# Batches pipelined over their border, and the third guess placed behind the third tile of probabilities

## The chip, the core and the metric

The kernel runs on 1 core of a Trainium2 chip. A core has five engines that run beside each other: TensorE (PE: matmuls, with their weight loads listed as PEld), VectorE (DVE), ScalarE (ACT), GpSimd (POOL) and SyncE (SP, which issues the DMAs here). Each runs its own instructions in order; semaphores order the engines among each other. The metric is the device time of one execution in microseconds, as the median of several runs.

## What is computed

Eight batches of 1024 rows of 256 numbers go through two attention blocks, each with a residual:

```
x = x + attn1(layernorm(x))       # 16 heads of 64, 4 heads of keys, RoPE, causal,
                                  # only the 64 largest scores of a row are kept
x = x + ffn(layernorm(x))         # 16 heads of 16 over q = x@Wq, k = x@Wk, v = x@Wv
                                  # softmax over the queries, z = out @ Wo,
                                  # z = l2norm(z) @ Wff, z = gelu(l2norm(z))
```

```
topk_vals, _ = jax.lax.top_k(scores, TOP_K)
threshold = topk_vals[..., -1:]
scores = jnp.where(scores < threshold, NEG_INF, scores)
weights = jax.nn.softmax(scores, axis=-1)
```

The threshold of a row is found by guesses: a first one from mean and variance, two corrected by counting how many scores lie above the guess before, and then the 16 largest values below the third guess (the window), from which the 64th is chosen.

## The kernel before

The loop over the batches (`Fori(0, B)`, on every engine) holds one whole batch. A batch begins with the load of x, `layer_norm(x_in, ...)`, the turning of xn into xnT (`turn_sequence` on PE, `take_turned` on ACT), and the projections and rotations of the first group of keys and queries. Then come the heads. Each head j has 8 row tiles i of 128 rows and (i + 1) * 128 columns. The heads overlap in a software pipeline that is written out by hand for each engine; in iteration j

- DVE (L1213 to L1266) finishes the variances of head j, searches the windows of head j-1 (`take_window`, tile by tile behind POOL), makes the first and second guess of head j, chooses the thresholds of head j-1 (`choose`), makes the third guess of head j with the limit for POOL, and then, tile by tile, the probabilities of head j-1 between the scores of head j+1 that it takes over from PE. `take_flags` and `search_again` redo the rows whose window missed.
- ACT counts with `Sign` and a running sum three times per head (`count(j, 0..2)`, L716), copies PE's turned probabilities of head j-2 (`take_some`, L735) between the first two, and makes the exponentials of head j-1 behind the second (`exponentials1`, L723).
- POOL removes the scores above the limit (`take_off`, two instructions for each tile, L890 and L893) and adds the rotated halves (`add_ropes`).
- PE makes the flags of head j-1, the scores of head j+1, and then turns the probabilities of head j-1 and multiplies them with v, tile by tile with ACT's copies between (`turn_probs` L516, `values` L529). In the gaps it projects the next group's q, k and v (`project_early`), and every fourth head the output (`project_out`, taken by DVE in `add_out`).

"Head j" below means this iteration j. Behind the heads come the second layer norm, the split of q and k into bf16 parts that go through DRAM, the second attention (four chunks of 32 tiles, L626, L639, L804, L1297), and then the tail: output projection with Wo (L662), norm (L820, L823, L1306 to L1312), turning (L443), Wff (L673), norm again, GELU (L836), residual on POOL (L920), and the store (L428). Two score buffers in PSUM, two buffers for turned tiles and two for rotations are used in a fixed order; the lists `S_USES`, `T_USES` and `R_USES` give each use its number, and a use waits until the one before it in its buffer is freed.

The order around the third guess is, on DVE:

```
if j >= 1:
    thr_at = choose(j - 1)
...
if j < HEADS:
    third_guess(j)
if j > GH and j % GH == 2:
    add_out(j // GH - 1)
if j >= 1:
    take_flags(j - 1)
if j >= 2:
    take_out(j - 2)
```

## Time and profile before

| | |
|---|---|
| Time, median of 3 runs (lowest, highest) | 9783.87 us (9742.09, 9823.52) |
| Profiled execution: own time, span | 9723.28 us, 9721.5 us |
| PE busy | 6382.0 us (66%) |
| DVE busy | 7453.1 us (77%) |
| ACT busy | 5431.5 us (56%) |
| POOL busy | 4247.0 us (44%) |
| Mean granted clock of TensorE | 0.790 |
| DMA | 198.41 MB, mean 20 GB/s |

The busy shares are means over stages that have different limits, so the tables of single stretches say more. A row of the order of time gives the start, the length, engine, line, operation, what is written from what, and in brackets how long the engine was idle before it and what ended that. "issue" means that nothing which the profile shows was waited for.

### The profile page before, as it was taken

How to read it: one execution, taken by the hardware profiler on the slowest of the kernel's cores; microseconds unless marked ns; L12 is line 12 of the kernel's file. 1: busy time of each engine (PE TensorE's matmuls, PEld its weight loads, DVE VectorE, ACT ScalarE, POOL GpSimd, SP SyncE). 2: the span in 40 equal slices, each digit the busy share in tenths (PEclk: the TensorE clock that was granted, in tenths of full speed). 3: DMA queues.
4: the chain of work that ended last, by engine and by line, in shares of the span. 5: the costliest groups of instructions: out<-in, count | busy, mean ns of one | idle time of the engine just before them, and what ended most of it. 6: DMA issues, size and time to landing. Idle time of an engine off the chain costs nothing. (4 is left out here: it accounts for less than half of the span.)

```text
span 9721.5 us, 117814 instructions
## 1 busy us (share of the span) xinstructions
PE 6382.0 (66%) x30080; PEld 3898.8 (40%) x30080; DVE 7453.1 (77%) x17236; ACT 5431.5 (56%) x11120; POOL 4247.0 (44%) x2383
## 2 busy tenths in 40 slices
PE   5675756567567675666757757575675776756667
PEld 3454234352344523444235542353433444234442
DVE  6887768877588776888758877587875887768876
ACT  3555646456456564555645656464564565645656
POOL 4564046550456504555036650454513665045640
PEclk7777978779778797777877879777787787977778
DMA  0000100001000010000100001000010000100001
GB/s 25 5 6 2 70 18 5 5 2 70 18 5 6 2 70 18 5 5 2 70 18 5 6 2 70 18 6 5 2 70 18 6 6 2 70 18 5 6 15 61
DMA packets 99505, 198.41 MB, mean 20 GB/s; under 512 B 7552, under 2 KB 24320, under 8 KB 98560
## 3 DMA queue, kind: packets, MB, share of 16 engines
q1 hardware_dynamic: 98688, 189.50, 5.5%
q8 instruction: 270, 4.42, 0.2%
q14 instruction: 547, 4.48, 0.1%
HBM read 113.98 MB, written 75.50 MB: 19 GB/s over the span
## 5 line engine op out<-in xcount | busy, mean ns | idle before, releaser
L890 POOL TENSOR_SCALAR big<-big,limit 128x256 f32<-128x256 f32 (+6 forms) x896 | 2359.5, 2633 | 2135.4 <-DVE limit L1101 2135.4
L716 ACT ACTIVATE sign<-big,guess 128x256 bf16<-128x256 f32 (+6 forms) x2688 | 2185.3, 816 | 463.2 <-DVE guess L1048 268.3
L496 PE MATMUL banks<-kT,qT 128*128 128x512 f32 (+3 forms) x3072 | 1499.9, 620 | 901.2 <-DVE firsts L993 553.8
L529 PE MATMUL banks<-v,probT 128*128 128x64 f32 x9216 | 1369.1, 305 | 703.3 <-ACT probT L735 703.3
L529 PEld LDWEIGHTS banks<-v,probT 128*128 128x128 f32 x9216 | 1346.6, 227 | 772.4 <-ACT probT L735 528.4
L893 POOL TENSOR_TENSOR big<-big 128x256 f32<-128x256 f32 (+6 forms) x896 | 1445.7, 1613 | 74.8
L1297 DVE TENSOR_REDUCE nmax<-banks 128x1 f32<-128x1024 f32 x1024 | 1216.3, 1215 | 210.5 <-PE banks L626 203.0
L804 ACT ACTIVATE big<-banks,nmax 128x1024 f32<-128x1024 f32 x1024 | 1128.6, 1113 | 237.9 <-PE banks L639 189.1
L496 PEld LDWEIGHTS banks<-kT,qT 128*128 128x128 f32 x3072 | 616.2, 233 | 1516.3 <-DVE firsts L993 616.0
L735 ACT ACTIVATE probT<-banks 128x512 f32<-128x512 f32 (+3 forms) x1536 | 687.4, 486 | 899.2 <-PE banks L516 898.0
L752 ACT ACTIVATE spread<-mean_var 128x7 f32<-128x7 f32 x128 | 26.6, 208 | 1964.0 <-DVEq L1035 1964.0
L1178 DVE SCALAR_TENSOR_TENSOR big<-big,thr 128x128 f32<-128x128 f32 (+7 forms) x1024 | 977.8, 962 | 91.8 <-ACT big L723 47.4
L456 PE MATMUL banks<-xnT,w 128*128 128x512 f32 x1536 | 820.0, 696 | 317.6 <-DVE big L988 310.3
L913 POOL TENSOR_TENSOR vscaled<-big,rinv 128x64 f32<-128x64 f32 x256 | 75.2, 294 | 1941.6 <-DVE rinv L1292 1941.6
L516 PE MATMUL banks<-ident,big 128*128 128x128 f32 x4608 | 851.7, 329 | 68.5 <-DVE big L1178 68.5
L1109 DVE MAX8 window<-big 128x8 f32<-128x256 f32 (+6 forms) x896 | 732.5, 818 | 174.4 <-POOL big L893 125.3
L626 PE MATMUL banks<-big 128*128 128x512 bf16 x2048 | 651.5, 409 | 315.2 <-ACT big L804 239.6
L988 DVE TENSOR_SCALAR_CACHE_REDUCE big<-banks 128x128 f32<-128x128 f32 (+7 forms) x1024 | 769.9, 752 | 105.7 <-PE banks L499 99.3
L1113 DVE MAX8 window<-big 128x8 f32<-128x256 f32 (+6 forms) x896 | 741.9, 828 | 30.9
L516 PEld LDWEIGHTS banks<-ident,big 128*128 128x128 f32 x4608 | 701.5, 187 | 112.1 <-DVE big L1178 90.2
L1111 DVE MATCH_REPLACE8 big<-window,big 128x256 f32<-128x256 f32 (+6 forms) x896 | 725.1, 809 | 0.0
L723 ACT ACTIVATE big<-big,nbias 128x128 f32<-128x128 f32 (+7 forms) x1024 | 695.5, 762 | 1.4
(129 smaller groups left out, 7864.2 us busy)
## 6 DMA issues: line engine op xcount, KB each, us to landing
big<-q_stack SPq DMA_DIRECT2D x128, 256.0 KB
big<-k_stack SPq DMA_DIRECT2D x128, 256.0 KB
w<-in_w SPq DMA_DIRECT2D x32, 832.0 KB, 4.5
q_stack<-big SPq DMA_DIRECT2D x64, 256.0 KB, 2.5
k_stack<-big SPq DMA_DIRECT2D x64, 256.0 KB, 3.0
q_stack<-rope SPq DMA_DIRECT2D x64, 256.0 KB, 5.8
k_stack<-work SPq DMA_DIRECT2D x40, 256.0 KB, 7.2
x_in<-in_x SPq DMA_DIRECT2D x8, 1024.0 KB, 7.8
```

The lines of the kernel that those rows point to most:

```text
L456: last = nc.tensor.matmul(score[s_slot(*use)][:, m * HALF:(m + 1) * HALF], w1[:, c, w:w + P], xnT[:, c, n * HALF:(n + 1) * HALF], start=(c ...
L496: nc.tensor.matmul(score[s_slot(*use)][:, a:e], qT[:, h // 2, i * P:(i + 1) * P], kT[:, h % 2, a:e], start=True, stop=(e < n))
L516: last = nc.tensor.transpose(turn[t_slot(*use)][:, (m % 4) * P:(m % 4 + 1) * P], tile(expo, i)[:, m * P:(m + 1) * P], ident[:, :])
L529: last = nc.tensor.matmul(pv[j % 2][:, i * DH:(i + 1) * DH], probT[:, i % 2, m, :], v1[:, j // GH % 2, m, :], start=(m == 0), stop=(m == i))
L716: nc.scalar.activation(sign[:, n % 2, 0:(i + 1) * P], xs(j, i), ACT.Sign, bias=guess[:, j % 2, m, i:i + 1], accum_out=signs[:, j % 2, m, i ...
L804: nc.scalar.activation(exp2[:, t % EXPS, :], score2[t % RING2][:, :], ACT.Exp, bias=nmax2[:, t:t + 1], accum_out=sum2[:, t:t + 1]).then_in ...
L890: nc.gpsimd.tensor_scalar(tile(rest, i), xs(j, i), limit[:, j % 2, i:i + 1], REMOVED, ALU.is_gt, ALU.mult).then_inc(over_ready, 1)
L893: nc.gpsimd.tensor_tensor(tile(rest, i), tile(rest, i), xs(j, i), ALU.add).then_inc(z_done, 1)
L988: op = nc.vector.tensor_scalar(xs(j, i), score[s_slot(*use)][:, 0:(i + 1) * P], 1.0, None, ALU.mult, ALU.max, accum_out=rowmax[:, j % 2, i ...
L1113: nc.vector.max(window[:, i - FIRST, 8:16], r).then_inc(topz_done, 1)
L1178: nc.vector.scalar_tensor_tensor(out=tile(expo, i), in0=xs(j, i), scalar=thr[:, j % 2, i:i + 1], in1=tile(expo, i), op0=ALU.is_ge, op1=ALU ...
L1297: nc.vector.tensor_reduce(nmax2[:, t:t + 1], score2[t % RING2][:, :], AX.X, ALU.max, negate=True).then_inc(nmax2_ready, 1)
```

## The change

The loop's cut moves. A head part is written as `heads(turn, batch, js)` with the iterations `FORE` (0 to 5) and `AFT` (6 to 17). Ahead of the loop stand the first norm, the first projections and `FORE` of batch 0; the loop runs 7 times and holds `AFT` of a batch, its second block without the tail, and `FORE` of the next batch; behind it stand `AFT`, the second block and the tail of the last batch. The class `Order` numbers the uses of the buffers over this cut.

Two pieces of work move into the heads of a neighbouring batch. The next batch's x is loaded after head 5, its statistics are taken on DVE in head 11, xn is written in head 12, turned on PE at the end of iteration 12 and copied on ACT in head 13; its first q, k and v are projected in iterations 13 to 15 as a fifth group, and rotated in heads 14 to 16. The tail of the batch before moves into heads 0 to 5: output projection on PE behind the scores of head 1, copies to SBUF on ACT in head 1, squares, norm and scaling in heads 1 and 2, turning at the end of iteration 2 with ACT's copies in head 3, Wff on PE in iteration 3 with copies in head 4, squares, norm, GELU, residual and store in heads 4 and 5. z, zn and the output share xn's buffer, znT lies in `shared`, and the second xnT in probT's. The results of Wo and Wff are both copied to SBUF now; before, the second norm and the GELU read PSUM.

Apart from that, `third_guess(j)` for j of 1 and more moves from behind `choose` to behind `probabilities(j - 1, 2)`.

```diff
+SPLIT = 6
+LAST_AT = 3
+GUESS_AT = 2
+NORM_AT = 12
...
+FORE, AFT = range(SPLIT), range(SPLIT, HEADS + 2)
...
+S_ORDER = Order(INTRO + FIRSTS + over(FORE, slot_scores),
+                over(AFT, slot_scores) + MIDDLE,
+                FIRSTS + over(FORE, slot_scores, True, True),
+                over(AFT, slot_scores, False) + MIDDLE + TAIL2)
...
+        znT = shared[:, 2:4, :]
+        z = xn
+        squares = sb("squares", [P, ST, D], BF16)
+        xnT2 = probT[:, :, :, :].rearrange("p a t q -> p (a t q)").rearrange("p (c s) -> p c s", c=DC)
...
+            with sp.Fori(0, B - 1) as b:
+                load_x(b + 1)
+                weights(Turn("loop", b, True), b, True)
+                stack(b)
+                first_weights(Turn("loop", b, False), b + 1)
+                store(b)
...
+                if not t.aft:
+                    scores(0)
+                for j in js:
                     if 1 <= j <= HEADS:
                         flags(j - 1)
                     if j + 1 < HEADS:
                         scores(j + 1)
+                    if j == 0 and before:
+                        before_out()
                     if 1 <= j <= HEADS:
                         turn_probs(j - 1, 0)
                         turn_probs(j - 1, 1)
                     project_early(j)
+                    if j == LAST_AT and before:
+                        before_last()
                     if 1 <= j <= HEADS:
                         values(j - 1, 0)
                         for i in range(2, ST):
                             turn_probs(j - 1, i)
                             values(j - 1, i - 1)
                         values(j - 1, ST - 1)
+                    if j == NORM_AT and t.part != "end":
+                        turn_norm1(t)
+                    if j == LAST_AT - 1 and before:
+                        before_turned()
                     if j > GH and j % GH == 1:
...
+                pe.wait_ge(exp2_ready, (b + 1) * (NCH * TILES2) + EXP0)
+
+            first = Turn("pre", 0, False)
+            turn_norm1(first)
+            heads(first, -1, "intro")
+            heads(first, 0, FORE)
+            with pe.Fori(0, B - 1) as b:
+                heads(Turn("loop", b, True), b, AFT)
+                second(Turn("loop", b, True), b)
+                heads(Turn("loop", b, False), b + 1, FORE)
+            final = Turn("end", B - 1, True)
+            heads(final, B - 1, AFT)
+            second(final, B - 1)
+            heads(Turn("end", B - 1, False), B, "out")
...
+                def before_copied(name, before):
+                    for n in range(2):
+                        use = (name, n)
+                        act.wait_ge(filled, s_use(t, *use) + 1)
+                        nc.scalar.activation(z[:, n * (ST // 2):(n + 1) * (ST // 2), :],
+                                             score[s_slot(t, *use)][:, :].rearrange("p (s d) -> p s d", d=D),
+                                             ACT.Copy).then_inc(z_ready, 1)
+                        act.wait_ge(z_ready, (b - 1) * 4 + (before + n + 1))
+                        act.sem_inc(freed[s_slot(t, *use)], 1)
+
+                def before_squares(m):
+                    for st in range(ST):
+                        if m == 1:
+                            act.wait_ge(l2_sum, (b - 1) * (2 * ST) + (st + 1))
+                        nc.scalar.activation(squares[:, st, :], z[:, st, :], ACT.Square,
+                                             accum_out=ss[:, m, st:st + 1]).then_inc(l2_sum, 1)
+
+                def before_norm(m):
+                    act.wait_ge(l2_sum, (b - 1) * (2 * ST) + (m + 1) * ST)
+                    nc.scalar.activation(nrm[:, m, :], ss[:, m, :], ACT.Sqrt).then_inc(l2_sqrt, 1)
+
+                def before_gelu():
+                    act.wait_ge(l2_step, (b - 1) * 4 + 4)
+                    for st in range(ST):
+                        nc.scalar.activation(z[:, st, :], z[:, st, :], ACT.Gelu,
+                                             scale=rnrm[:, 1, st:st + 1]).then_inc(gelu_ready, 1)
...
+                        if j == NORM_AT and t.part != "end":
+                            deviation(t, "norm1")
+                        if j == 2 and before:
+                            before_norm(0)
+                        if j == LAST_AT + 2 and before:
+                            before_norm(1)
                         count(j, 0)
+                    if j == 1 and before:
+                        before_copied("out2", 0)
                     if j >= 2:
                         take_some(j - 2, range(2))
-                    if j % GH == 0 and j < HEADS:
+                    if j >= GH and j % GH == 0 and (j < HEADS or t.part != "end"):
                         take_v(j // GH)
+                    if j == LAST_AT + 1 and before:
+                        before_copied("last", 2)
                     if j >= 2:
                         take_some(j - 2, range(2, ST))
+                    if j == LAST_AT and before:
+                        take_turned(znT, t, "last", znT_ready)
+                    if j == NORM_AT + 1 and t.part != "end":
+                        take_turned(xnT, t, "norm1", xnT_ready)
                     if j < HEADS:
                         count(j, 1)
                     if j > GH and j % GH == 2:
                         take_o1(j // GH - 1)
+                    if j == LAST_AT + 2 and before:
+                        before_gelu()
                     if 1 <= j <= HEADS:
                         exponentials1(j - 1)
+                    if j == 1 and before:
+                        before_squares(0)
+                    if j == LAST_AT + 1 and before:
+                        before_squares(1)
                     if j < HEADS:
                         count(j, 2)
...
+                    if j == LAST_AT + 2:
+                        if before:
+                            before_added()
+                        take_x()
...
+                def before_inverse(m):
+                    dve.wait_ge(l2_sqrt, (b - 1) * 2 + (m + 1))
+                    nc.vector.tensor_scalar(nmx[:, m, :], nrm[:, m, :], L2_EPS, None, ALU.max).then_inc(l2_step, 1)
+                    dve.wait_ge(l2_step, (b - 1) * 4 + (2 * m + 1))
+                    nc.vector.reciprocal(rnrm[:, m, :], nmx[:, m, :]).then_inc(l2_step, 1)
+                    if m == 0:
+                        dve.wait_ge(l2_step, (b - 1) * 4 + 2)
+                        for st in range(ST):
+                            nc.vector.tensor_scalar(z[:, st, :], z[:, st, :], rnrm[:, 0, st:st + 1], None,
+                                                    ALU.mult).then_inc(zn_ready, 1)
...
+                    if j == 2 and before:
+                        before_inverse(0)
+                    if j == LAST_AT + 2 and before:
+                        before_inverse(1)
+                    if j == NORM_AT and t.part != "end":
+                        dve.wait_ge(stored, b * 16 + ONE)
+                        hold(dve)
+                        normalize(x_in, t, "norm1", (1,))
...
-                    if j < HEADS:
+                    if j == 0:
                         third_guess(j)
+                    if j == NORM_AT - 1 and t.part != "end":
+                        dve.wait_ge(x_loaded, b * 16 + 32)
+                        hold(dve)
+                        normalize(x_in, t, "norm1", (0,))
...
                             if 0 < i < ST:
                                 probabilities(j - 1, i)
+                            if i == GUESS_AT and j < HEADS:
+                                third_guess(j)
                             if i >= 1 and j + 1 < HEADS:
```

Three places show the order of instructions before and after. On PE at the end of the second attention, before: the last values, then the whole tail, and the loop's jump (`wff` is the last projection's weight, `shared` the second attention's output).

```order
L639 MATMUL banks<-big,vscaled 32x512 x8
L657 REGISTER_ALU
L662 MATMUL banks<-wo,shared 128x256 x32
L439 REGISTER_ALU
L440 REGISTER_ALU
L443 MATMUL banks<-ident,xn 128x128 x8
...
L673 MATMUL banks<-wff,xnT 128x256 x16
L447 REGISTER_ALU
L447 COMPARE_AND_BRANCH
```

After, at the same place, the first scores of the next batch (from kT and qT) follow the last values:

```order
L783 MATMUL banks<-big,vscaled 32x512 x8
L800 ISA
L583 REGISTER_ALU
L584 REGISTER_ALU
L593 MATMUL banks<-kT,qT 128x128
L596 MATMUL banks<-mask_bf,ident_bf 128x128
L593 MATMUL banks<-kT,qT 128x256
```

So the tail and the first norm and projections no longer stand between the two.

On PE in iteration 3, between v's projection and the first values (`wff` and `shared` are the tail's last projection), before and after:

```order
L478 MATMUL banks<-w,xnT 128x64 x8
L474 REGISTER_ALU
L478 MATMUL banks<-w,xnT 128x64 x8
L523 REGISTER_ALU
L529 MATMUL banks<-v,probT 128x64
```

```order
L574 MATMUL banks<-w,xnT 128x64 x8
L570 REGISTER_ALU
L574 MATMUL banks<-w,xnT 128x64 x8
L687 MATMUL banks<-wff,shared 128x256 x8
L683 REGISTER_ALU
L687 MATMUL banks<-wff,shared 128x256 x8
L620 REGISTER_ALU
L626 MATMUL banks<-v,probT 128x64
```

Wff's two halves now stand ahead of the first values, and use the score buffers behind v's two.

On DVE around the third guess (`excess` to `limit`), before, with its end ahead of the flags (`found`) and the first tile of probabilities (`big,psum<-big,thr`):

```order
L1140 TENSOR_REDUCE thr<-picked 128x7
L1055 REGISTER_ALU
L1056 SCALAR_TENSOR_TENSOR excess<-signs,search 128x7
...
L1101 TENSOR_SCALAR limit<-guess 128x7
L1146 REGISTER_ALU
L1147 CAST found<-banks 1x8
L1186 RECIPROCAL prinv<-psum 128x8
L1189 TENSOR_TENSOR shared<-banks,prinv 128x8x64
L1177 REGISTER_ALU
L1178 SCALAR_TENSOR_TENSOR big,psum<-big,thr 128x128
```

After, the flags follow the choice, and the guess stands behind the third tile of probabilities (128x384):

```order
L1350 TENSOR_REDUCE thr<-picked 128x7
L1356 REGISTER_ALU
L1357 CAST found<-banks 1x8
L1396 RECIPROCAL prinv<-psum 128x8
L1399 TENSOR_TENSOR shared<-banks,prinv 128x8x64
L1387 REGISTER_ALU
L1388 SCALAR_TENSOR_TENSOR big,psum<-big,thr 128x128
...
L1388 SCALAR_TENSOR_TENSOR big,psum<-big,thr 128x384
L1265 REGISTER_ALU
L1266 SCALAR_TENSOR_TENSOR excess<-signs,search 128x7
...
L1311 TENSOR_SCALAR limit<-guess 128x7
```

So the limit, for which POOL waits, comes behind three tiles of probabilities and the first tile of scores.

## Rows read from the trace of the kernel before

**Rows 1.** The page's first line.

```profile
span 9721.5 us, 117814 instructions
```

**Rows 2.** Stretches: length, busy PE, PEld, DVE, ACT, POOL, clock, DMA, GB/s.

```profile
2429.20:2515.40 86.20, 49.20 (x180) 33.11 (x181) 14.17 (x43) 21.90 (x57) 15.25 (x16) 0.78 0.12 39
2515.40:2554.30 38.90, 27.75 (x109) 15.12 (x108) 28.18 (x99) 12.53 (x32) 2.53 (x2) 0.92 0.07 23
2554.30:3343.40 789.10, 506.85 (x2374) 353.61 (x2374) 666.44 (x1719) 456.52 (x974) 475.39 (x234) 0.76 0.01 4
...
3443.50:3623.90 180.40, 141.29 (x750) 26.11 (x750) 152.68 (x160) 148.68 (x260) 9.10 (x31) 0.93 0.18 66
```

**Rows 3.** Order of time of DVE in the border.

```profile
2428.99 0.18 DVE L1292 RECIPROCAL rinv<-sum 128x4 f32<-128x4 f32 x1 [1.40 <-ACT big L804]
...
2453.38 2.19 DVE L1312 TENSOR_SCALAR xn<-big,rnrm 128x256 f32<-128x256 f32 x8
...
2486.29 2.71 DVE L940 BATCH_NORM_STATS2 stats<-x_in 128x6 f32<-128x256 f32 x8 [16.29 <-DMA x_in<-in_x]
...
2515.38 0.29 DVE L988 TENSOR_SCALAR_CACHE_REDUCE big<-banks 128x128 f32<-128x128 f32 x1 [2.05 <-PE banks L499]
```

**Rows 4.** Order of time of PE in the border.

```profile
2429.68 1.92 PE L639 MATMUL banks<-big,vscaled 128*32 128x512 f32 x16 [1.49 <-POOL vscaled L913]
...
2454.13 3.83 PE L443 MATMUL banks<-ident,xn 128*128 128x128 f32 x16 [7.22 <-DVE xn L1312]
2458.77 8.94 PE L673 MATMUL banks<-wff,xnT 128*128 128x256 f32 x32 [0.81 <-ACTq L691]
```

**Rows 5.** Order of time of ACT in head 4.

```profile
2724.26 1.08 ACT L735 ACTIVATE probT<-banks 128x512 f32<-128x512 f32 x2 [1.08 <-PE banks L516]
...
2731.03 1.28 ACT L723 ACT_TABLE_LOAD   x1
```

**Rows 6.** Order of time of DVE in head 4.

```profile
2722.23 1.21 DVE L1109 MAX8 window<-big 128x8 f32<-128x1024 f32 x1
...
2727.20 0.26 DVE L1140 TENSOR_REDUCE thr<-picked 128x7 f32<-128x112 f32 x1
2731.04 0.17 DVE L1056 SCALAR_TENSOR_TENSOR excess<-signs,search 128x7 f32<-128x7 f32 x1 [3.59 <-ACT sign L716]
...
2732.74 0.15 DVE L1147 CAST found<-banks 1x8 int32<-1x8 f32 x1
...
2733.71 0.34 DVE L1178 SCALAR_TENSOR_TENSOR big<-big,thr 128x128 f32<-128x128 f32 x1
```

**Rows 7.** Order of time of PE in iteration 3.

```profile
2714.59 0.69 PE L529 MATMUL banks<-v,probT 128*128 128x64 f32 x2 [8.48 <-ACT probT L735]
...
2724.49 3.46 PE L529 MATMUL banks<-v,probT 128*128 128x64 f32 x30
```

**Rows 8.** Sums of waits: us in total, times, longest.

```profile
DVE acc L1204 <- PE banks L560: 297.5, 64, 8.0
...
DVE excess L1056 <- ACT sign L716: 265.6, 77, 9.7
...
DVE big L988 <- PE banks L499: 99.3, 238, 2.4
```

**Rows 9.** Order of time of ACT over a border, GELU and the loop's jump.

```profile
1242.07 3.26 ACT L836 ACTIVATE big<-banks,rnrm 128x256 f32<-128x256 f32 x8
1248.24 1.28 ACT L695 ACT_TABLE_LOAD   x1 [2.91 <-issue]
```

**Rows 10.** Order of time of DVE at a jump into the second search.

```profile
2797.13 1.50 DVE L1161 COPY work<-big 128x1024 f32<-128x1024 f32 x1 [5.99 <-issue]
```

**Rows 11.** Order of time of POOL, the last addition of three heads.

```profile
2716.66 2.36 POOL L893 TENSOR_TENSOR big<-big 128x1024 f32<-128x1024 f32 x1
...
2761.21 2.37 POOL L893 TENSOR_TENSOR big<-big 128x1024 f32<-128x1024 f32 x1
...
2895.65 3.11 POOL L893 TENSOR_TENSOR big<-big 128x1024 f32<-128x1024 f32 x1
```

648 lines of the change are left out of this document (382 added, 266 removed).

## The prediction

> **What bounds the kernel now.** I read the table of stretches first, for one batch (the third; a batch takes 1194.7 us there), then the idle times of each engine in order of time, then the sums of waits. The span is 9721.5 us [rows 1]. In the table [rows 2] four stretches matter. The 16 heads take 789.1 us, and DVE is busy for 666.4 of them (84%); no other engine reaches 65%. The second attention takes 180.4 us with DVE busy for 152.7 and ACT for 148.7. In the border between two batches, 86.2 us from the last inverse of one batch to the first scores of the next, DVE works for 14.2 us; and in the 38.9 us until head 0 has its limit, for 28.2. So DVE is the bound in the heads, and the border is a chain that hardly anything runs beside: projection of the second attention, norms, last projection, GELU, store, load of x, norm, projections, scores.
>
> The order of time shows that chain on DVE [rows 3]: the last inverse at 2428.99, then little groups with idle times between them (16.29 us for x alone), and the first score tile at 2515.38. On PE [rows 4] the second attention ends at 2431.60 (2429.68 + 1.92).
>
> In the heads two chains race within each head. DVE searches windows and chooses; ACT counts signs, copies turned probabilities and counts again. In head 4 the choice ends at 2727.46, but the third guess can start only at 2731.04, 3.59 us later, since ACT's second count ends then [rows 6]. Such waits for counts sum to 265.6 us, 33 a batch [rows 8]. Behind that count ACT loads its table (1.28 us) and only then makes the exponentials [rows 5] that the probabilities need. So whatever is put into ACT ahead of the exponentials in a head is paid by DVE, unless ACT was early there.
>
> **The change part by part.**
>
> *The border goes.* The next batch's keys and queries exist already, so PE makes score tiles right behind the last values, at 2431.60, and DVE takes the first about 0.8 us later (0.48 of matmul and the mask's). That is 2515.38 - 2432.4 = 83.0 us less. In the stretch of head 0 the two rotations (they lay in DVE's wait for the first count) and the projections ahead of the second scores fall away: I take 2 us of the 10.7 idle there [rows 2], bounds 0 and 4. Gain: 85 us at each of the 7 borders. Moved PE work of head 0 (the output projection behind head 1's scores) lies beside the 35 us in which POOL and DVE make head 0's windows, and costs nothing; without that cover it would be 14 us.
>
> *What the border's work costs in the heads*, for each border:
> - Head 2: first inverse and the scaling of z on DVE, 2.19 us for the eight [rows 3] and four small ones of 0.2: **3.1**, on DVE's own path.
> - Head 3: PE turns z at the end of its previous iteration, and ACT copies it between the probabilities' copies and the second count. ACT's last copy ends at 2725.34 [rows 5]; PE's values end at 2727.95 [rows 7]; the four turned groups took 3.83 [rows 4], the last copy 0.6: 2.6 + 3.8 + 0.6 = **7.0** later for count, table and exponentials. ACT has no lead in this head, so all is paid.
> - Head 4: PE's last projection needs the two score buffers that ACT's copies of v set free, and those come when ACT's copies of the first two tiles do. PE, which idles for 8.48 us before that [rows 7], can use none of it: 8.94 [rows 4] + about 0.5 of copy run in series with ACT: **9.4**. If the buffers were free earlier it would be 1.
> - Head 5: GELU with its table between second count and exponentials, 3.26 + 1.28 [rows 9], and 0.4 on DVE: **5.0**.
> - Head 11: the statistics of x, 2.71 [rows 3] and 0.8 of small ones on DVE: **3.3**, less the wait for flags. Head 12: writing xn, on DVE as long as z's scaling, goes into ACT's lateness there (as head 4's 3.59) and costs 0. Head 13: turning xn, as head 3: **7.0**. The rotations of heads 14 to 16 lie in such waits or in the drain, 0; bound 5 if ACT were not late.
> - The loop's jump now lies between heads 5 and 6. No row shows it on DVE, where x's load hid it. Across the old jump ACT waited 2.91 us for nothing that the profile shows [rows 9]; DVE's jump into the second search took 5.99 [rows 10]. I take **3**, nearest to the same kind of jump, bounds 0 and 6.
>
> The Trainium skill (Runtime: NRT & Kernel Launch, Instruction fetch mechanics) says that a taken branch out of the fetched window must fetch its target before the engine goes on, which speaks against a jump between two heads. By that rule the upper bound would hold, and the sum be 21 us higher (3 us on 7 borders). The 2.91 and 5.99 us agree with a price, not with which of them applies.
>
> Sum: 3.1 + 7.0 + 9.4 + 5.0 + 3.3 + 7.0 + 3 = 37.8 us. Net gain per border 85 - 38 = 47, times 7 = **329 us**. As bounds: with ACT early in heads 3, 4, 5 and 13 by 4 to 5 us each the cost is 20; with PE at the lower of its two clock levels in the added work (the heads' 0.76 in [rows 2] is a mix of 1 and 0.5; 9 + 2 x 4 would double) and a jump of 6, about 63.
>
> *The third guess* keeps its nine operations (1.70 us, 2731.04 to 2732.74, [rows 6]) and moves behind `take_flags`, `take_out` and three probability tiles. Three things follow.
> - Where ACT is late (head 4): before, wait 3.59, guess 1.70, flags and take_out 0.97, then the first probability. After: DVE waits directly for the first exponential, table 1.28 and 0.4 behind the count, then three tiles, then 1.70. Up to the first probability and with the guess, before 3.59 + 2.67, after 3.59 + 1.7 + 1.7: **0.7 worse** in the five heads of this kind. Elsewhere I take 0.3 (bounds 0 and 0.7), because the flags' way over PE is no longer covered by the guess: together 6 a batch.
> - In heads 6, 10 and 14 DVE waits for the output projection (297.5 us in all, [rows 8]); the guess ran inside that wait and no longer does: 1.7 each, 5.1 a batch. In the drain POOL starts later by the three tiles, about 4.
> - For it: DVE's waits for score tiles (99.3 us, 12.4 a batch, [rows 8]) shrink, since PE gets 1.7 us ahead; heads 0 and 1, where DVE has little else to do, keep the larger part, so I take 4.6 (bounds 0 and 12). And the first three tiles no longer run beside POOL: I take 0.3 in each of 14 heads, 4.4 (the first cost 0.34 at 2733.71 beside POOL, so little can be won).
> Sum 6 + 5.1 + 4 - 9 = 6 a batch, **48 us** slower in all; bounds -5 and +20 a batch. POOL's pass begins some 5 us later. The next windows had only 2722.23 - 2719.02 = 3.2 us of slack in head 4 [rows 6, 11], but there ACT is late by as much.
>
> The tail of the last batch stays, with two more copies: +3.
>
> All: 9721.5 - 329 + 48 + 3 = 9443 us, 278 less. The profiled execution took 9723.3 us, below all three runs shown; from their median, 9783.87 - 278 = 9506, rounded **9500 us**.
>
> **The rivals.**
> *The cover holds.* ACT turns out early enough, or PE's added work is done before ACT asks. For it: ACT waits long for each head's variances. Against it: that wait lies ahead of the count, not behind it. Cost 20 a border, third guess 0: 9784 - 7 x 65 = 9330.
> *The heads eat it.* PE works cold, the jump is dear, the guess costs 15 a batch: 9784 - 7 x 22 + 8 x 15 = 9750, within 1%. For it: PE's clock in the heads is 0.76 [rows 2], so turned groups do get slow.
> *POOL becomes the bound (slower).* From a limit through POOL's pass of 31 us (from about 2732.7 [rows 6] to 2761.21 + 2.37 [rows 11]), the last window 3.7, choice 1.3, then the way to the new limit, now some 6.3 instead of 1.7: 42.3 us, against heads of 49 on average (789.1 / 16). If the pass grew because it now meets the second guess and other two-input work of DVE, the short heads would follow POOL first. It ends on the other side from a pass of about 40.4 us, 51.7 - 49 = 2.7 us a head too long: 13 heads x 8 batches x 2.7 us are the net gain of 278. At 42 to 43 us: 13 x 8 x 5 = 520, less 278, 10030. For it: the same addition took 2.36 and 3.11 us [rows 11]. Against it: that is 0.75 in a pass, not 8.
> The Trainium skill (SBUF — State Buffer, Who interferes with whom) has the rule behind this: a DVE instruction with two SBUF inputs and a GpSimd instruction that reads SBUF lock each other out, for the whole instruction. The trace agrees in kind with the 3.11.
>
> **How the numbers follow.** Forecast 0.50, cover 0.20, heads eat it 0.20, POOL 0.10. The range 9290 to 9700 takes in the forecast, the cover case with some 40 us beyond, and the better half of the third case. About 1% is what a measurement of this kernel tells from no change, so faster means under 9686: 0.50 + 0.20 + 0.09 = 0.79; within 1% 0.12; slower 0.09.
>
> **What would show it.** Right: the first score tile about 3 us behind the last inverse of each batch; the limit of head 0 some 40 us behind it; DVE waiting about 7 us for the first exponential in heads 3 and 13, 13 in head 4, 5 to 9 in head 5; a gap near 3 us between heads 5 and 6. Wrong: waits of DVE for POOL's additions in most heads (POOL is the bound), waits in heads 3, 4, 5 and 13 no longer than in 8 and 12 (cover), or a border that still waits for something I took as done, such as weights or x.

## The result and the profile after

| | before | changed |
|---|---|---|
| Time, median (lowest, highest) | 9803.69 us (9742.09, 9850.88) | 9516.60 us (9509.05, 9551.98) |
| Ratio, 95% interval | | 0.9718 [0.9655, 0.9780] |
| Profiled execution: own time, span | 9723.28 us, 9721.5 us | 9551.98 us, 9549.9 us |

The change saves 287 us between the medians; 278 were forecast, and 9500 us. Two more comparisons on other occasions (below) gave 0.9771 and 0.9753, so the gain is 2.3 to 2.8%. The spans of the two profiled executions differ by only 172 us: the execution of before lies below all four times of its kernel, that of the changed kernel is the highest of its four. In what follows stretches are therefore compared by their median over the batches.

The first lines of the page of the changed kernel:

```profile
span 9549.9 us, 116055 instructions
PE 6449.3 (68%) x30080; PEld 3927.4 (41%) x30080; DVE 7458.5 (78%) x17236; ACT 5442.9 (57%) x11129; POOL 4203.8 (44%) x2383
```

The busy times are those of before within 1.1%: nothing was removed, work moved beside other work. The table of stretches for the third batch, in the form of [rows 2]: from the last inverse to the first score tile, head 0 to its limit, the heads to the limit of head 15, second attention.

```profile
2380.32:2383.44 3.12, 2.44 (x20) 0.99 (x21) 0.18 (x1) 0.36 (x1) 0.29 (x1) 1.00 0.00 0
2383.44:2423.55 40.11, 30.34 (x111) 18.93 (x111) 25.17 (x95) 13.73 (x31) 0.00 (x0) 0.87 0.00 1
2423.55:3271.70 848.15, 557.56 (x2496) 388.13 (x2496) 686.51 (x1768) 482.05 (x1036) 483.94 (x249) 0.74 0.02 7
3375.50:3554.60 179.10, 141.68 (x750) 26.16 (x750) 152.47 (x160) 148.59 (x260) 9.06 (x31) 0.93 0.21 72
```

The border shrank from 86.20 to 3.12 us, the heads grew from 789.1 to 848.15. The second attention stayed (180.4 and 179.1), and the stretch between heads and second attention grew from 100.1 to 103.8. The order of time of DVE in this batch shows where the heads grew. In order: the last inverse and the first scores; the count of head 0; the scaling of z in head 2; waits of heads 3, 4 and 5; the jump; waits of head 8, which holds no inserted work; the writing of xn in head 12; head 13; the output projection in head 14.

```profile
2380.32 0.18 DVE L1542 RECIPROCAL rinv<-sum 128x4 f32<-128x4 f32 x1 [1.40 <-ACT big L1003]
2383.44 0.29 DVE L1198 TENSOR_SCALAR_CACHE_REDUCE big<-banks 128x128 f32<-128x128 f32 x1 [2.94 <-PE banks L596]
2401.26 0.17 DVE L1266 SCALAR_TENSOR_TENSOR excess<-signs,search 128x7 f32<-128x7 f32 x1 [5.94 <-ACT sign L852]
...
2479.69 5.03 DVE L1427 TENSOR_SCALAR xn<-xn,rnrm 128x256 f32<-128x256 f32 x8
...
2564.26 0.35 DVE L1388 SCALAR_TENSOR_TENSOR big<-big,thr 128x128 f32<-128x128 f32 x1 [4.87 <-ACT big L859]
2614.64 0.15 DVE L1357 CAST found<-banks 1x8 int32<-1x8 f32 x1 [8.12 <-PE banks L604]
2619.28 0.35 DVE L1388 SCALAR_TENSOR_TENSOR big<-big,thr 128x128 f32<-128x128 f32 x1 [3.58 <-ACT big L859]
2620.74 0.48 DVE L1388 SCALAR_TENSOR_TENSOR big<-big,thr 128x256 f32<-128x256 f32 x1 [1.10 <-ACT big L859]
2673.39 0.35 DVE L1388 SCALAR_TENSOR_TENSOR big<-big,thr 128x128 f32<-128x128 f32 x1 [1.47 <-ACT big L859]
2723.01 0.39 DVE L1237 TENSOR_SCALAR nbias<-rowmax 128x8 f32<-128x8 f32 x1 [3.21 <-issue]
...
2867.39 0.15 DVE L1357 CAST found<-banks 1x8 int32<-1x8 f32 x1 [5.32 <-PE banks L604]
2871.31 0.35 DVE L1388 SCALAR_TENSOR_TENSOR big<-big,thr 128x128 f32<-128x128 f32 x1 [2.86 <-ACT big L859]
...
3055.50 7.43 DVE L1166 TENSOR_SCALAR xn<-x_in,mv,rstd 128x256 f32<-128x256 f32 x8
3137.39 0.15 DVE L1357 CAST found<-banks 1x8 int32<-1x8 f32 x1 [5.46 <-PE banks L604]
3144.68 0.35 DVE L1388 SCALAR_TENSOR_TENSOR big<-big,thr 128x128 f32<-128x128 f32 x1 [6.23 <-ACT big L859]
3203.34 1.23 DVE L1414 TENSOR_TENSOR acc<-banks,acc 128x1024 f32<-128x1024 f32 x1 [16.74 <-PE banks L657]
```

And the sums of DVE's waits in the changed kernel, which answer to [rows 8] (us in total, times, longest):

```profile
DVE acc L1414 <- PE banks L657: 431.2, 64, 17.0
DVE big L1388 <- ACT big L859: 263.9, 130, 7.0
DVE found L1357 <- PE banks L604: 144.7, 66, 8.1
DVE window L1319 <- POOL big L1065: 134.6, 73, 2.7
DVE excess L1266 <- ACT sign L852: 47.4, 8, 5.9
```

The waits for counts fell from 265.6 to 47.4 us, as the guess moved. In their place stand waits for exponentials (263.9, 47.4 before), for the flags (144.7; none before) and for the output projection (431.2 instead of 297.5). The waits for POOL are small: it did not become the bound.

### The profile page after: what moved, and what is told of

Its sections match the earlier page's. It is cut to its first block and busy times, and to the rows that moved or that the text cites. A ratio compares the mean times of both kernels' runs of the same rounds, so it can differ in the third digit from the quotient of the medians.

```text
span 9549.9 us, 116055 instructions
## 1 busy us (share of the span) xinstructions
PE 6449.3 (68%) x30080; PEld 3927.4 (41%) x30080; DVE 7458.5 (78%) x17236; ACT 5442.9 (57%) x11129; POOL 4203.8 (44%) x2383
## 5 line engine op out<-in xcount | busy, mean ns | idle before, releaser
L593 PE MATMUL banks<-kT,qT 128*128 128x512 f32 (+3 forms) x3072 | 1577.8, 653 | 984.0 <-DVE firsts L1203 786.1
L626 PE MATMUL banks<-v,probT 128*128 128x64 f32 x9216 | 1342.7, 301 | 481.0 <-ACT probT L871 481.0
L626 PEld LDWEIGHTS banks<-v,probT 128*128 128x128 f32 x9216 | 1320.1, 223 | 560.4 <-ACT probT L871 295.6
L1065 POOL TENSOR_TENSOR big<-big 128x256 f32<-128x256 f32 (+6 forms) x896 | 1411.3, 1575 | 74.7
L593 PEld LDWEIGHTS banks<-kT,qT 128*128 128x128 f32 x3072 | 659.7, 249 | 1630.7 <-DVE firsts L1203 844.7
L1388 DVE SCALAR_TENSOR_TENSOR big<-big,thr 128x128 f32<-128x128 f32 (+7 forms) x1024 | 904.3, 889 | 316.2 <-ACT big L859 263.9
L1319 DVE MAX8 window<-big 128x8 f32<-128x256 f32 (+6 forms) x896 | 732.3, 817 | 183.9 <-POOL big L1065 134.6
L613 PE MATMUL banks<-ident,big 128*128 128x128 f32 x4608 | 832.0, 323 | 63.1 <-DVE big L1388 63.1
L613 PEld LDWEIGHTS banks<-ident,big 128*128 128x128 f32 x4608 | 681.4, 183 | 106.6 <-DVE big L1388 80.1
```

Source lines behind the costliest of these rows:

```text
L593: nc.tensor.matmul(score[s_slot(t, *use)][:, a:e], qT[:, h // 2, i * P:(i + 1) * P], kT[:, h % 2, a:e], start=True, stop=(e < n))
L613: last = nc.tensor.transpose(turn[t_slot(t, *use)][:, (m % 4) * P:(m % 4 + 1) * P], tile(expo, i)[:, m * P:(m + 1) * P], ident[:, :])
L626: last = nc.tensor.matmul(pv[j % 2][:, i * DH:(i + 1) * DH], probT[:, i % 2, m, :], v1[:, j // GH % 2, m, :], start=(m == 0), stop=(m == i))
L1065: nc.gpsimd.tensor_tensor(tile(rest, i), tile(rest, i), xs(j, i), ALU.add).then_inc(z_done, 1)
L1388: nc.vector.scalar_tensor_tensor(out=tile(expo, i), in0=xs(j, i), scalar=thr[:, j % 2, i:i + 1], in1=tile(expo, i), op0=ALU.is_ge, op1=ALU ...
```

## The experiments

Each time below is the median of its own runs; a ratio is against the kernel before on the same chip.

**The two parts apart.** The changed kernel again, as the measure for the others:

> The changed kernel once more, for comparisons on one chip and for a second profile. Every theory: 9510 to 9550 us, 0.97 of the kernel before. The profiled execution of the changed kernel took 9552 us, the highest of its four times, so a profile some 35 us shorter is likely; if the table of stretches shows where the two profiles differ, that is what a difference of such size may hold.

9524.91 us, 0.9771 [0.9749, 0.9793]; the profiled execution had 9534.5 us. On another chip:

> The changed kernel once more, on the same chip as the next three runs, since the kernel before took 9750 us on one chip and 9812 us on another, and the runs with pieces moved were not made beside it. If ratios carry over: 0.972 to 0.977 of before. If it is the absolute times that carry over: 9510 to 9530 us.

9511.27 us, 0.9753 [0.9727, 0.9780]. For this kernel absolute times carry over between chips better than ratios (medians of 9511 to 9525 us), since it is the kernel before that spreads (9688 to 9851 us over all runs).

Then the third guess put back:

```diff
-                    if j == 0:
+                    if j < HEADS:
                         third_guess(j)
...
-                            if i == GUESS_AT and j < HEADS:
-                                third_guess(j)
```

> The changed kernel with the third guess of every head back behind the choice; all else stays. The prediction's term for the moved guess was 48 us (6 a batch). The trace after bears out more: in the stretches between choices that hold none of the inserted work (heads 6 to 15 of the last batch, heads 0 to 3 of the first) the heads got longer by some 15 us a batch. Theory 1 (the move costs 15 a batch): 100 to 120 us shorter than the changed kernel, DVE waiting for counts some 250 us again, for the first exponential 50 instead of 264 us, for the flags near 0 instead of 145. Theory 2 (the prediction's size): 30 to 60 us shorter. Theory 3 (the move is neutral or a gain once batches are pipelined): within 20 us or longer.

9486.78 us, 0.9736 [0.9711, 0.9762]: 38 us shorter than the changed kernel. That is near theory 2, the size that the prediction gave the move (48), and a third of theory 1. Once more, on the chip of the run just above:

> The changed kernel with the third guess put back behind the choice, again. By the first comparison it is 38 us shorter than the changed kernel (ratio lower by 0.0035). Theory 1 (the moved guess costs the 48 us of the prediction, or somewhat less): 25 to 55 us shorter. Theory 2 (the 38 us were chance, the move is neutral as it was in the kernel before): within 15 us.

9484.90 us, 0.9731 [0.9705, 0.9756], 26 us shorter; so the move costs 26 to 38 us in the pipelined kernel, and the pipeline alone gains about 260 (0.9736 and 0.9731 of the medians of before on those chips, 9750.15 and 9757.62).

The third guess alone, in the kernel before:

```diff
-                    if j < HEADS:
+                    if j == 0:
                         third_guess(j)
...
                                 probabilities(j - 1, i)
+                            if i == 2 and j < HEADS:
+                                third_guess(j)
```

> The kernel before with nothing but the third guess moved behind the third tile of probabilities. Theory 1: 100 to 130 us longer than before (ratio 1.010 to 1.013). Theory 2 (the prediction's 48 us): ratio 1.003 to 1.007. Theory 3: ratio 1.000 or less. The sum of this run's loss and the gain of the run with the guess put back tells whether the two parts of the change add up.

9747.58 us, 0.9995 [0.9978, 1.0012]: nothing, as theory 3 has it. Theory 1 falls, and the 48 us are too much here. The page's engines and DVE's sums of waits of this run say why:

```profile
PE 6340.1 (65%) x29968; PEld 3863.3 (40%) x30080; DVE 7364.6 (76%) x17236; ACT 5437.1 (56%) x11120; POOL 4207.0 (43%) x2383
DVE acc L1204 <- PE banks L560: 424.9, 64, 16.9
DVE big L1178 <- ACT big L723: 187.9, 119, 3.6
DVE found L1147 <- PE banks L507: 73.6, 76, 5.3
DVE excess L1056 <- ACT sign L716: 6.4, 8, 0.8
```

DVE is busy for 88 us less than before (7364.6 against 7453.1). 72 of these are in the probabilities: POOL starts later, and 673 us of them instead of 838 run beside it. DVE's idle time, the span less the busy time, is 88 us more (2356.0 against 2268.4). The waits only change their names: 259 us less for counts, and 127, 140 and 74 us more for the output projection, the exponentials and the flags.

The clock has a part in this as well. In each head PE turns the tiles of probabilities, ACT copies them, and PE multiplies them with v: the chain of turned tiles below, measured from ACT's first copy to its last. With the guess alone it takes 16.7 us in head 4 and 9.3 in head 5 (medians), before 11.1 and 16.6, at granted clocks of 0.50 and 1.00 against 0.81 and 0.51. No run holds the clock fixed, so the zero is a net of the move and of these shifts.

In the pipelined kernel DVE saves busy time too (7526.4 with the guess put back, 7457.9 in the second profile of the changed kernel), but its idle time grows by 150 us. The rows with the guess put back:

```profile
PE 6340.4 (67%) x29968; PEld 3855.4 (41%) x30080; DVE 7526.4 (80%) x17236; ACT 5437.3 (58%) x11129; POOL 4243.2 (45%) x2383
DVE excess L1266 <- ACT sign L852: 381.7, 71, 13.0
DVE acc L1414 <- PE banks L657: 296.6, 64, 7.9
```

Here the waits for the output projection are those of before (297.5), and with the guess alone the longest is 16.9. So the 16.74 us in head 14 belong to the moved guess, not to the projections of the next batch.

Where the move costs more than in the kernel before, the choices show. From that of head 15 to that of head 16, the seven batches with a successor take 37.7 us in all seven profiles of pipelined kernels with the guess behind the choice, and 47.5 in all four with the moved guess (runs further below included). In the last batch, which holds no work of a next one, it is 42.4 against 44.5, and in the kernel before and with the guess alone 42.1 against 44.1. The chain of head 15 in the third batch, first with the guess put back and then in the changed kernel:

```profile
3260.30:3269.60 9.30, 8.96 (x83) 8.96 (x84) 8.94 (x14) 5.34 (x15) 5.09 (x4) 1.00 0.00 0
3243.60:3260.30 16.70, 16.40 (x80) 16.40 (x81) 15.84 (x27) 5.56 (x14) 5.28 (x5) 0.50 0.00 0
```

It is so in all of these batches, and makes 7.4 of the 9.8 us. Against the 2 us of the kernel before, 7.7 us on each of seven borders are 54 us: enough for what the move costs here and not there. Why the chain gets the lower clock with the moved guess is not shown.

A further run had asked whether work ahead of a chain makes it slow. In the kernel before, it fills PE in that place:

```diff
-                        for m in range(4 * u, min(4 * u + 4, i + 1)):
+                        for _ in range(24 if i == 1 and 12 <= j <= 14 else 1):
+                            for m in range(4 * u, min(4 * u + 4, i + 1)):
```

> The kernel before; in iterations 13 to 15 PE repeats the two turned groups of the second probability tile 24 times (46 extra ones, some 7 to 10 us) just ahead of the chain of turned tiles and values, where it was idle for 12.6 us in head 14 of the third batch. The result is the same. It tells why the output projection is 9 us later in head 14 of the changed kernel, where the next batch's projections (7.1 us at a granted clock of 0.99) stand in that place and the chain behind them took 16.8 us at 0.58 instead of 11.2. Theory 1 (work there costs the chain its clock): the chain of copies takes 16.7 instead of 11.3 us in heads 14 and 15, DVE's wait for the output projection in head 14 grows by 4 to 6 us, and the kernel takes 30 to 90 us longer (ratio 1.003 to 1.009). Theory 2 (the clock is not what it depends on, it was ACT's lateness from turning x): no chain is longer, ratio 0.998 to 1.002.

9757.26 us, 1.0008 [0.9982, 1.0034]. Theory 1 falls for this kernel: the chain still took 11.3 and 11.5 us (medians over the batches) in heads 14 and 15, behind filled PE; in head 16 it fell from 16.7 to 9.3 us, and the stretch of heads 15 to 16 stayed at 42 us.

**What the inserted work costs.** A table worked out from the order of time of DVE: the time from the end of one choice to the end of the next, by head, as the median over the batches (us). A row over several heads is the sum of their medians, the last row the mean of the seven borders. "Changed" is the first profile of the changed kernel, "pieces moved" the second run of the version with all pieces moved, below.

| from choice to choice | before | guess alone | guess put back | changed | pieces moved |
|---|---|---|---|---|---|
| heads 1 to 2 | 47.1 | 42.6 | 51.6 | 49.8 | 47.1 |
| 2 to 3 | 51.2 | 54.0 | 51.2 | 50.8 | 53.7 |
| 3 to 4 | 41.3 | 43.6 | 47.9 | 48.4 | 45.6 |
| 4 to 5 | 54.8 | 58.4 | 63.1 | 64.1 | 63.0 |
| 5 to 6 | 53.0 | 43.0 | 51.2 | 51.9 | 51.2 |
| 6 to 11 | 274.7 | 272.8 | 279.1 | 282.7 | 281.2 |
| 11 to 12 | 40.9 | 42.7 | 52.1 | 51.4 | 42.3 |
| 12 to 13 | 55.8 | 56.2 | 54.9 | 51.1 | 55.9 |
| 13 to 16 | 147.4 | 151.4 | 152.2 | 166.9 | 146.4 |
| 16 over the border to 1 | 406.1 | 402.9 | 324.7 | 324.2 | 322.2 |

With the guess put back the heads grow by 37.1 us (sum of the differences), and the border falls by 81.4. Rows hide opposite changes: in that from 13 to 16, the stretch from head 13 to 14 grows by 12.6 us (41.0 to 53.6) and the next two fall by 3.4 and 4.4, where waits for counts lay before (4.07 and 4.21 us in the third batch). Three runs, built on the kernel with the guess put back, moved pieces to cheaper places.

The writing of xn, out of POOL's pass:

```diff
-                    if j == NORM_AT and t.part != "end":
-                        dve.wait_ge(stored, b * 16 + ONE)
-                        hold(dve)
-                        normalize(x_in, t, "norm1", (1,))
                     if j >= 1:
                         for i in range(FIRST + 1, FIRST + 4):
                             take_window(j - 1, i)
...
+                    if j == NORM_AT and t.part != "end":
+                        dve.wait_ge(stored, b * 16 + ONE)
+                        hold(dve)
+                        normalize(x_in, t, "norm1", (1,))
                     if j < HEADS:
                         third_guess(j)
```

> The changed kernel with the guess put back (the run guess_back, 0.9736 of before), and the eight writes of xn moved in head 12 from between the first windows, where POOL is at work, to just behind the choice and ahead of the third guess, where POOL has ended its pass. In the profiles the eight writes took 7.4 us in head 12 and 2.2 to 2.7 us in the border of the kernel before; the prediction took them as hidden. Theory 1 (they are slow because POOL works beside them, and DVE pays all of it): eight writes in 2.2 to 3 us, partly inside a wait for the count of 3.6 us; the stretch of heads 11 to 12 falls from 52 to 45 us, the kernel is 35 to 55 us shorter than guess_back (ratio 0.968 to 0.970). Theory 2 (they are slow for another reason, or the time is only moved): still 7 us, within 15 us of guess_back (0.972 to 0.975).

9505.59 us, 0.9713 [0.9681, 0.9746]: 19 to 21 us longer than the two runs without this edit by the time, 20 shorter by the ratio: nearest to theory 2. In the third batch, with the guess put back, first the kernel with the writes between windows, then that with the writes behind the choice:

```profile
3083.24 5.56 DVE L1166 TENSOR_SCALAR xn<-x_in,mv,rstd 128x256 f32<-128x256 f32 x8
3111.06 0.17 DVE L1266 SCALAR_TENSOR_TENSOR excess<-signs,search 128x7 f32<-128x7 f32 x1 [3.63 <-ACT sign L852]
```

```profile
3107.79 2.67 DVE L1166 TENSOR_SCALAR xn<-x_in,mv,rstd 128x256 f32<-128x256 f32 x8
3117.01 0.17 DVE L1266 SCALAR_TENSOR_TENSOR excess<-signs,search 128x7 f32<-128x7 f32 x1 [6.55 <-ACT sign L852]
```

POOL does make the writes slow (7.43 in the changed kernel, 5.56 here, 2.67 without it). But from the choice of head 11 (3055.35 and 3061.28) to the end of the wait it is 55.7 us in both: ACT's count ends then. The stretches of heads 11 to 13 sum to 107.0 us in both. This holds with the chain ahead of that count at 16.7 us, as it is in both rows. In two batches of the second profile with the guess put back it took 11.0 us; there DVE did not wait for the count, so the writes lay on its own path.

The statistics of x into DVE's wait in head 10, and the scaling of z behind the choice in head 2:

```diff
-                    if j == 2 and before:
-                        before_inverse(0)
                     if j == LAST_AT + 2 and before:
                         before_inverse(1)
...
+                    if j == 2 and before:
+                        before_inverse(0)
                     if j < HEADS:
                         third_guess(j)
-                    if j == NORM_AT - 1 and t.part != "end":
+                    if j == NORM_AT - 2 and t.part != "end":
```

> guess_back with two other pieces of the inserted DVE work moved: the statistics of x (2.7 and 0.8 us) from behind the choice in head 11 to ahead of the output projection's addition in head 10, where DVE waits 9.8 us for PE; and the scaling of z in head 2 (eight writes, 4.7 us beside POOL, 2.19 in the border before) from between the windows to behind the choice. Theory 1 (the first hides in the wait, the second gets as short as in the border): 3.5 and 2.5 us for each of 7 borders, 35 to 50 us shorter than guess_back (0.968 to 0.970). Theory 2 (a wait does not shrink by what is put into it, as PE or ACT are then held up too): within 15 us (0.972 to 0.975).

9457.27 us, 0.9655 [0.9629, 0.9682]. This chip's kernel before had 9812.2 us, so the ratio speaks for 79 us and the time for 30; in the profiles the heads take the same (843.6 us a batch, 843.8 with the guess put back). Heads 1 to 2 fell by 4.5 and 11 to 12 by 4.7 us, as theory 1 has it; heads 3 to 4 and 5 to 6 grew by 6.5 and 7.1, where the chains took 15.4 and 13.8 us (medians) instead of 9.3. The run alone does not settle the size.

The turnings split, so that ACT's copies leave the place ahead of the second count:

```diff
-                    if j == LAST_AT and before:
-                        take_turned(znT, t, "last", znT_ready)
-                    if j == NORM_AT + 1 and t.part != "end":
-                        take_turned(xnT, t, "norm1", xnT_ready)
                     if j < HEADS:
                         count(j, 1)
...
+                    for some in (range(2), range(2, T_SEQ)):
+                        if j == LAST_AT and before:
+                            take_turned(znT, t, "last", znT_ready, some)
+                        if j == NORM_AT + 1 and t.part != "end":
+                            take_turned(xnT, t, "norm1", xnT_ready, some)
+                        if j < HEADS and some == range(2):
+                            count(j, 2)
```

On PE groups 3 and 4 are turned behind the next head's scores.

> guess_back with the turning of z and of xn split: PE turns groups 1 and 2 at the end of iterations 2 and 12 and groups 3 and 4 behind the scores of the next iteration, and ACT copies them behind the exponentials and behind the third count, instead of ahead of the second count. The prediction priced each turning at 7.0 us, paid through ACT's count in heads 3 and 13. Theory 1 (that step is right): the waits for the second count in heads 3 and 13 (4.8 and 6.5 us) fall to under 1, the kernel is 60 to 98 us shorter than guess_back (0.963 to 0.967). Theory 2 (the time in these heads is PE's, from the next projections or from a lower clock in the chain of turned tiles): 0 to 30 us shorter (0.970 to 0.974).

9455.10 us, 0.9643 [0.9611, 0.9675], with the same doubt (32 us by the time, 91 by the ratio). The wait for the second count fell from 6.5 to 0 us in head 13, as theory 1 has it, and the stretch of heads 14 to 15 took back 4.9. In head 3 it stayed (4.8, now 5.2, medians), against the expectation. There ACT no longer copies z ahead of the count, but the chain of turned tiles was slower. The table of stretches in the third batch, first with the guess put back: PE's pause, the early projections and the pause behind them, the chain.

```profile
2553.00:2559.00 6.00, 0.20 (x1) 0.20 (x2) 5.49 (x23) 0.00 (x0) 5.92 (x3) 0.79 0.00 0
2559.00:2570.40 11.40, 9.16 (x16) 3.60 (x16) 10.74 (x32) 5.93 (x16) 9.00 (x4) 0.81 0.00 0
2570.40:2579.70 9.30, 9.02 (x84) 9.02 (x85) 8.95 (x14) 5.29 (x13) 5.09 (x4) 1.00 0.01 4
```

The same with the turnings split:

```profile
2533.00:2539.00 6.00, 0.25 (x1) 0.25 (x2) 5.50 (x23) 0.00 (x0) 5.92 (x3) 0.80 0.00 0
2539.00:2550.30 11.30, 9.19 (x16) 3.62 (x16) 10.64 (x32) 5.89 (x15) 8.94 (x4) 0.80 0.00 0
2550.30:2567.00 16.70, 16.38 (x80) 16.39 (x81) 16.00 (x27) 5.56 (x15) 5.08 (x4) 0.50 0.01 2
```

The last column but two is the granted clock: 1.00 in one chain, 0.50 in the other, 9.3 against 16.7 us for the same work. What PE did ahead of it is alike within 0.1 us. The 7.4 us are what the split had saved in head 3. They are not the split's doing: with the guess put back the chain of head 3 has the lower clock in 6 of the 14 batches of two profiles that hold the tail of a batch before, two of them in this profile. The waits for the second count in head 3, with the guess put back in the third batch (chain 9.3 us) and in the fifth (16.7), then with the split in the third (16.7):

```profile
2591.76 0.17 DVE L1266 SCALAR_TENSOR_TENSOR excess<-signs,search 128x7 f32<-128x7 f32 x1 [4.82 <-ACT sign L852]
4954.78 0.17 DVE L1266 SCALAR_TENSOR_TENSOR excess<-signs,search 128x7 f32<-128x7 f32 x1 [12.74 <-ACT sign L852]
2572.69 0.17 DVE L1277 SCALAR_TENSOR_TENSOR excess<-signs,search 128x7 f32<-128x7 f32 x1 [5.82 <-ACT sign L862]
```

At one and the same length of the chain, 16.7 us, the split saves 6.9 us; at 9.3 us the wait is 4.8 without it and nothing in the one batch of the split kernel with such a chain. So theory 1's step holds in head 3 too; it was hidden by the clock.

All three edits together, on two chips:

> guess_back with the edits of write_early, measure_scale and turn_split together. If the three prices add up as Theory 1 has them: 130 to 190 us shorter than guess_back, some 9300 us (0.953 to 0.960). If the waits of DVE for ACT and PE take up half of what is saved: 60 to 100 us (0.963 to 0.967). If the theories 2 hold: within 50 us (0.968 to 0.974).

9390.78 us, 0.9571 [0.9545, 0.9596]; and

> The run all_moved again: guess_back with statistics, scaling and writing of x and z at better places in DVE's order and the turnings split. Theory A (ratios carry over: 0.9571 against 0.9736): 150 to 165 us shorter than guess_back. Theory B (its profile, in which the heads are 7.5 us a batch shorter than in guess_back): 55 to 100 us shorter.

9353.13 us, 0.9595 [0.9569, 0.9621], 132 us shorter than the kernel with the guess put back and 158 shorter than the changed kernel on the same chip. This version beats both kernels. The first of the two was 96 us shorter than the kernel with the guess put back (on another chip), so by the times the gain lies between theory A (150 to 165) and theory B (55 to 100), or in B. By the profiles the heads take 836.3 and 827.0 us a batch instead of 843.8 and 845.2. Over eight batches that is 60 us, within B, and 146, just short of A. Last, the same with the guess at the third tile:

> all_moved with the third guess behind the third tile of probabilities, as the change has it. It tells whether the price of the moved guess hangs on where the inserted work lies. Theory 1 (the price is the three tiles by which POOL and the next windows start later, and does not hang on the inserts): 25 to 55 us longer than all_moved. Theory 2 (it came from ACT being late in the heads with inserted copies, which all_moved takes away): within 15 us of it, as in the kernel before.

9371.91 us, 0.9608 [0.9582, 0.9635]: 19 us longer, between the theories, beside 26 with the late copies on the same chip. Single runs of the two versions overlap (9353 to 9380 us here, 9311 to 9358 for all_moved_b), so that the guess costs less with the late copies away is not shown.

## Why the prediction came out as it did

The sum came within 10 us of the measured median difference, partly by luck: against the profiled execution's own time it gave 9443 us, and the profiled execution of the changed kernel had 9552. With the ratios 0.9718, 0.9771 and 0.9753 the gain is 276, 223 and 241 us of the 278. Luck is also in the sum of its steps, some of which missed by 7 to 10 us a border and cancelled. By its steps:

- **The border.** Right: 83.3 us less (86.39 from the inverse of [rows 3] to the first scores, now 3.12). Wrong: the 2 us in head 0. From the first score tile to the limit it is 40.1 us, 38.9 before; the rotations had lain in the wait for the first count, as the prediction says itself, so that wait is now 5.94 us and nothing was to be won. The stretch over the border fell by 81.4 us, not 85, already with the guess put back; head 0 and the second attention are each 0.8 us longer there in the mean.
- **Heads 3 and 4.** 7.0 and 9.4 predicted; 6.6 and 8.3 in the table (3 to 4, 4 to 5). The run with the turnings split bears out the 7.0 (6.9 at one clock). The waits in the changed kernel are near the forecast: 4.87 us of 7 in head 3, and 8.12 + 3.58 and another 1.10 on the second tile, 12.8 of the 13, in head 4, though two thirds of it under the name of the flags. The sign named against this, waits no longer than in heads 8 and 12, was badly chosen: head 8 waits 5.32 + 2.86 us, more than head 3, without inserted work. But it waited 4.54 for its count before, and head 3 not at all. Only the difference to before tells.
- **Head 5 and the jump.** The jump is 3.21 us, 3 were taken; the bound of 6 was not reached. (DVE waits in it six times, 19.7 us in all: for seven borders the loop jumps back six times.) The Trainium skill (Runtime: NRT & Kernel Launch, Instruction fetch mechanics) has a taken branch out of the fetched window wait for its target, and the trace agrees that the jump has a price. The term that missed is GELU with the jump: DVE waits 1.47 us for the exponential in this batch, and the stretch 5 to 6 is 1.8 us shorter than before with the guess put back (8.0 longer were forecast). The chain of turned tiles there took 16.6 us in the kernel before and 9.3 with the guess put back (medians). Batches with a chain of 16.7 us on both sides part the two: 53.1 us before, 58.3 in the run with the turnings split, so 5.2 were paid of the 8.0; and with 9.3 it is 51.2, so the clock gave 7.1 back, which was not in the term. Chains at half clock were named as a risk for the added work only; they are one for the work already there.
- **Head 2.** 3.1 predicted, 4.5 measured: the eight scalings took 5.03 us beside POOL, 2.19 without [rows 3]. The Trainium skill (SBUF — State Buffer, Who interferes with whom) counts tensor_scalar among the instructions that can take the path which DVE shares with GpSimd, one of the two then being shut out; these writes and those of xn (2.67 and 7.43 us) agree.
- **Heads 11 and 12.** 3.3 and 0 predicted, 10.3 measured with the guess put back (11 to 13). That writing xn costs nothing held only where the chain is slow: the run with the writes elsewhere has the same 107.0 us. What was short is the term for the statistics: with them the variances of head 12 came 5.9 us later (24.1 instead of 18.2 behind the choice, in the third batch), and the chain behind, from its third copy on, took 15.0 us at a granted clock of 0.50 instead of 10.1 at 0.81.
- **Heads 13 to 16.** 7.0 predicted; 4.8 with the guess put back. But this is a net: the stretch behind head 13 alone grew by 12.6 us, and waits that had lain in heads 14 and 15 gave 7.8 back. In the changed kernel DVE waits 5.46 + 6.23 us in head 13, where about 7 were named.
- **Together** the insertions cost 37.1 us a border by medians, 37.8 predicted. That is luck: head 5 with the jump came 9.8 us below its term, heads 11 and 12 7.0 above, and the stretch from 6 to 11, which had no term, took 4.4. By means over the batches it is 288 us in all (36.0 for each of 8 batches), 265 predicted.
- **The third guess.** 48 us predicted, 26 to 38 measured, in the bounds. That it would cost this by itself was wrong: alone it costs nothing (0.9995). The step that failed there is what POOL's absence is worth: 0.3 us in each of 14 heads, 35 us in all, was taken, and DVE's busy time fell by 88; the waits grew more as well, above all those for the output projection (5.1 us a batch taken, 16 measured), which now hold the wait for counts. And what the price in the pipelined kernel goes with was not among the terms: the chain of head 15 at 0.50 instead of 1.00.
- **The rivals.** POOL did not bind (134.6 us of waits for it in all). The cover did not hold: the insertions cost 37.1 us a border, not 20. The heads did not eat the gain either: the jump was cheap, and the guess cost 3 to 5 us a batch, not 15.

## What to carry to other kernels

Where two engines race within each iteration, price an insertion by which chain it lengthens, not by its length: writes that got 2.9 us shorter on DVE won nothing where ACT's count ended 55.7 us behind the choice either way. Before a stretch is called longer or shorter by an edit, compare batches whose chains had the same granted clock: the split turnings seemed to save nothing in head 3, and saved 6.9 us at one clock. A wait that is emptied in one place comes back under another name, so sum all waits of the engine, and its busy time, before a move is called a gain. And single pieces moved within such a race may show little in their profiles, while the pieces together gave 132 us.

## What was not expected of the hardware

The clock granted to TensorE splits the chain of turned tiles into few lengths, 9.3 us at 1.00 and 16.7 at 0.50 (2.4 and 1.2 GHz) with some between, and which of them a head gets can differ between batches of one execution (head 3) or go with one edit in every batch (head 15, with the place of the guess). Two profiled executions of the same kernel (all pieces moved), on two chips, took 9388.8 and 9308.9 us; these chains sum to 1694 and 1643 us, with 35 and 27 over 15 us among the 114 that hold no inserted work. Work put ahead of the chain in the kernel before did not slow it (it made one of three faster), and a pause of 2.5 us ahead of it went with either level. What decides it stays open. By these two executions, differences of several tens of us between single executions of this kernel tell little.
